# Expert tiles moved into the ends of the Mamba and the Griffin stage

## What was changed

Five expert tiles of each expert phase are computed inside the end of the stage before it. After the ranks of six of the eight steps, `dve_early` counts, for each expert, the tiles that are full already (at least five in all, whatever the tokens, since 1536 tokens leave at most 127 over in each of 8 experts) and makes a table of the first five. Their pieces (`x`, `up`, `h`, `hT`, `down`, `y`, loads and stores) are placed one by one among the last pieces of Mamba and of Griffin, on every engine. The table of the tiles that are left is made at one go (`A`, `B`, `C`) after the last ranks; those stand ahead of the third early tile's product. The last ranks and their scatter stay as they were. `keep_busy` is no longer called in either seam, and TensorE's wait for the experts' weights at the head of the expert phase is gone with the old function. The expert phase starts at tile 5, with tile 4's second half still to do. Both stages and the expert phases now share one set of PSUM banks and one buffer (`shared`), so tiles pass from one block to the next. Griffin's weights are loaded by SyncE's queue, four to a tile, the first four once the sixth tile's rows are normalised, instead of by GpSimd, three to a tile from the first. The bodies of the expert pieces are the same, moved to `moe_stage`.

```diff
+EARLY = 5
+EARLY_STS = NS - 2
...
-    def pe_group(pe):
-        pe.wait_ge(R["cum_done"], after(2 * NS))
+    EARLY_STEPS, EARLY_SIDE, A, B = 12, 17, 26, 31
+    cols = bank[:, first_col:first_col + E]
+    def pe_counts(pe, s, wait_cum, wait_hot, hot):
         pe_wait_bank(pe)
-        pe.matmul(bank[:, 0:E], c["ones"][:, :], r["cum"][:, 0, :], start=True, stop=True).then_inc(counts_ps, 1)
-    def dve_group(v):
-        n = [0]
+        if s == NS - 1:
+            pe.wait_ge(group_step, 1)
+        wait_cum(pe)
+        pe.matmul(cols, c["ones"][:, :], r["cum"][:, 0, :], start=True, stop=False)
+        wait_hot(pe)
+        pe.matmul(cols, c["ones"][:, :], hot[:, 0, :], start=False, stop=False)
+        pe.matmul(cols, c["ones"][:, :], hot[:, 1, :], start=False, stop=True).then_inc(counts_ps, 1)
...
+    def dve_early(v):
+        n = [0]
+        step = stepper(v, n)
         v.wait_ge(counts_ps, 1)
-        step(v.tensor_copy(counts, bank[:, 0:E]))
+        step(v.tensor_copy(so_far, cols))
+        step(v.tensor_tensor(early_over, wide(so_far, 2 * EARLY_STS),
+                             c["thresh"][:, 1:1 + 2 * EARLY_STS].unsqueeze(1).to_broadcast([P, E, 2 * EARLY_STS]), ALU.is_ge))
+        step(v.tensor_reduce(full, early_over, AX.X, ALU.add))
+        step(v.tensor_tensor_scan(full_ends, c["ones"][:, 0:E], full, 0.0, ALU.mult, ALU.add))
+        step(v.tensor_scalar(full_spare, full, -1.0, float(ROOM), ALU.mult, ALU.add))
+        step(v.tensor_tensor(early_past, c["tile_no"][:, 0:EARLY].unsqueeze(2).to_broadcast([P, EARLY, E]), rep(full_ends, EARLY),
+                             ALU.is_ge))
+        step(v.tensor_reduce(early_expert, early_past, AX.X, ALU.add))
+        step(v.tensor_tensor(early_past, early_past, rep(full_spare, EARLY), ALU.mult))
+        step(v.tensor_reduce(early_skip, early_past, AX.X, ALU.add))
+        step(v.tensor_tensor(early_row, early_skip, c["tile_no"][:, 0:EARLY], ALU.add))
+        step(v.tensor_scalar(rows[:, 0:EARLY], early_row, float(P), c["part"][:, :], ALU.mult, ALU.add))
+        step(v.tensor_copy(table[:, 0:EARLY], early_expert[0:1, :]))
+        assert n[0] == EARLY_STEPS
+    def dve_early_side(v):
+        n = [EARLY_STEPS]
+        step = stepper(v, n)
+        step(v.tensor_tensor(before, full_ends, full, ALU.subtract))
+        step(v.tensor_scalar(before, before, float(EARLY), None, ALU.min))
+        step(v.tensor_scalar(taken, full_ends, float(EARLY), None, ALU.min))
+        step(v.tensor_tensor(early, taken, before, ALU.subtract))
+        step(v.tensor_scalar(part_after, early[:, 0:1], float(P), c["part"][:, :], ALU.mult, ALU.add))
+        assert n[0] == EARLY_SIDE
+    def dve_A(v):
+        n = [EARLY_SIDE]
+        step = stepper(v, n)
+        v.wait_ge(counts_ps, 2)
+        step(v.tensor_copy(counts, cols))
+        step(v.tensor_tensor(over, wide(counts, NT), c["thresh"][:, :].unsqueeze(1).to_broadcast([P, E, NT]), ALU.is_gt))
+        step(v.tensor_reduce(need[:, :], over, AX.X, ALU.add))
+        step(v.tensor_tensor(rem, need[:, :], early, ALU.subtract))
+        step(v.tensor_tensor_scan(ends[:, :], c["ones"][:, 0:E], rem, 0.0, ALU.mult, ALU.add))
+        step(v.tensor_scalar(last, ends[:, E - 1:E], -1.0, None, ALU.add))
...
+        assert n[0] == A
...
+    def dve_B(v):
+        n = [A]
+        step = stepper(v, n)
+        step(v.tensor_scalar(tile, c["tile_no"][:, 0:L], last, None, ALU.min))
+        step(v.tensor_tensor(past, tile.unsqueeze(2).to_broadcast([P, L, E]), rep(ends[:, :], L), ALU.is_ge))
...
+        assert n[0] == B
+    def dve_C(v):
+        n = [B]
+        step = stepper(v, n)
+        step(v.tensor_scalar(spare[:, 0:E - 1], spare[:, 0:E - 1], float(ROOM), None, ALU.add))
...
+        step(v.tensor_tensor(rows[:, EARLY:MAXT], row, stop, ALU.min))
+        v.tensor_copy(table[:, EARLY:MAXT], expert[0:1, :])
+        v.tensor_scalar(small_i[:, 0:1], ends[0:1, E - 1:E], float(EARLY), None, ALU.add)
+        v.tensor_scalar(small_i[:, 2:3], last[0:1, :], float(EARLY), None, ALU.add)
+        step(v.tensor_scalar(small_i[:, 1:2], ends[0:1, E - 1:E], 16.0, 16.0 * EARLY, ALU.mult, ALU.add))
...
+            if t == 0 and s == NS - 1:
+                pe_counts(pe, s - 2)
             if t == 0 and s > 1:
                 R3(pe, s - 2)
...
+            if (s, t) == (NS - 1, 1):
+                pe.wait_ge(sz_done, after(NT))
+                M["pe_x"](pe, 0)
+                G["table_made"](pe)
+                pe.wait_ge(xc_done, after(3 * NS))
+                first = M["pe_gate"](pe, 0)
             pe_ygT(pe, s, t)
+            if (s, t) == (NS - 1, 1):
+                pe.wait_ge(M_done, after(NT))
+                pe.wait_ge(bt_done, after(NT))
+                M["pe_gate_up"](pe, 0, first)
             if t == 0 and s:
                 R2(pe, s - 1)
             pe_out(pe, s, t)
         def pe_end(pe):
             R1, R2, R3 = R["pe"]
-            spare = winT[:, 0, 0:512]
+            x, up, hT, down = (M["pe_" + n] for n in "x up hT down".split())
             R3(pe, NS - 2)
-            keep_busy(pe, 3, b[5], c, spare)
+            x(pe, 1)
+            pe.wait_ge(y2_done, after(NT))
+            hT(pe, 0)
+            up(pe, 1)
             R1(pe, NS - 1)
+            pe.wait_ge(S_done, after(NT + 1))
+            down(pe, 0)
             R2(pe, NS - 1)
-            keep_busy(pe, 2, b[5], c, spare)
+            x(pe, 2)
+            hT(pe, 1)
+            pe_counts(pe, NS - 1)
             R3(pe, NS - 1)
-            pe_group(pe)
+            up(pe, 2)
+            down(pe, 1)
+            x(pe, 3)
+            hT(pe, 2)
+            up(pe, 3)
+            down(pe, 2)
+            x(pe, 4)
+            hT(pe, 3)
+            up(pe, 4)
...
+            if not ahead:
+                G["early"](v)
+                M["dve_pick"](v, 0)
+                M["dve_pick_again"](v, 0)
+                G["early_side"](v)
...
         def dve_end(v):
             R0, _, R2, R3 = R["dve"]
+            rows, h, y, hT = (M["dve_" + n] for n in "x h y hT".split())
+            dve_soft(v, 1)
+            rows(v, 1)
+            h(v, 0)
             dve_x(v, NS - 1, 1)
             R0(v, NS - 1)
             R3(v, NS - 2)
             R["dve_shift"](v, NS - 1)
-            dve_soft(v, 1)
-            for piece in (R2, R3):
-                piece(v, NS - 1)
-            dve_group(v)
+            hT(v, 0)
+            rows(v, 2)
+            h(v, 1)
+            y(v, 0)
+            hT(v, 1)
+            R2(v, NS - 1)
+            rows(v, 3)
+            R3(v, NS - 1)
+            G["A"](v)
+            G["B"](v)
+            G["C"](v)
+            h(v, 2)
+            y(v, 1)
+            hT(v, 2)
+            M["dve_norm"](v, 4)
+            h(v, 3)
+            M["dve_pick"](v, 5)
+            hT(v, 3)
+            y(v, 2)
+            h(v, 4)
...
+            if (s, t) == (NS - 1, 1):
+                g_.wait_ge(z_ps, after(NT))
+                M["pool_load"](g_, 0)
             pool_state(g_, s, t)
             pool_y(g_, s, t)
+            if (s, t) == (NS - 1, 1):
+                M["pool_load_again"](g_, 0)
+                M["pool_load"](g_, 1)
...
         def pool_end(g_):
             R0, R2, R3, R4 = R["pool"]
+            load, load_again, store = (M["pool_" + n] for n in "load load_again store".split())
             R2(g_, NS - 2)
+            load(g_, 2)
             R3(g_, NS - 2)
             R0(g_, NS - 1)
             pool_scatter(g_, NS - 2)
+            load(g_, 3)
+            load_again(g_, 1)
+            store(g_, 0)
             R4(g_, NS - 2)
-            for piece in (R2, R3, pool_scatter):
-                piece(g_, NS - 1)
+            R2(g_, NS - 1)
+            load(g_, 4)
+            pool_scatter(g_, NS - 1)
+            load_again(g_, 2)
+            store(g_, 1)
+            g_.wait_ge(r["scattered"]["ra_"], 32 * NS)
+            load(g_, 5)
+            load_again(g_, 3)
+            store(g_, 2)
...
+def moe_phase(nc, r, M, loads=(), taps=None, scales=(), aside=None, then=None):
+    small_i, sems = r["small_i"], M["sems"]
+    xs_done = sems.loop_sems[2]
+    def load_count(e):
+        return e.value_load(small_i[0:1, 0:1], min_val=NT, max_val=NT + E - 1)
+    def load_last(e):
+        return e.value_load(small_i[0:1, 2:3], min_val=NT - 1, max_val=NT + E - 2)
+    def pe_tile(pe, s):
+        M["pe_up"](pe, s)
+        M["pe_x"](pe, s + 1)
+        M["pe_down"](pe, s - 1)
+        M["pe_hT"](pe, s)
+    def act_tile(act, s):
+        M["act_silu"](act, s)
+        M["act_x"](act, s + 1)
+    def dve_tile(v, s):
+        M["dve_x"](v, s + 1)
+        M["dve_h"](v, s)
+        M["dve_y"](v, s - 1)
+        M["dve_hT"](v, s)
+    def pool_tile(g, s):
+        M["pool_load"](g, s + 2)
+        M["pool_load_again"](g, s)
+        M["pool_store"](g, s - 1)
+    with nc.Block() as block:
+        @block.tensor
+        def _(pe):
+            M["pe_x"](pe, EARLY)
+            M["pe_hT"](pe, EARLY - 1)
```

(240 more changed lines are left out.)

295 lines of the change are left out of this document (123 added, 172 removed).

## What the kernel has to compute

```python
x = L0_attn_a_u                                        # (1, 2048, 256)
x = x + mamba(_layernorm(x), ...)                      # 8 heads of 64, state 128, chunks of 32
x = x + ffn(_layernorm(x), router_w, gate_w, up_w, down_w)
x = x + griffin(_layernorm(x), ...)                    # conv, RG-LRU, gated MLP of 768
x = x + ffn(_layernorm(x), router_w, gate_w, up_w, down_w)

def ffn(x, router_w, gate_w, up_w, down_w):            # router (256, 8), gate and up (8, 256, 512), down (8, 512, 256)
    route = sigmoid(x @ router_w)
    best, prob = argmax(route, axis=1), max(route, axis=1)
    out = zeros_like(x)
    for e in range(8):
        h = silu(x @ gate_w[e]) * (x @ up_w[e])
        out += where(best == e, h @ down_w[e], 0)
    return out * prob
```

## The kernel as it stood

| | before |
| --- | --- |
| median of 3 runs | 887.72 us (885.29 to 889.6) |
| the profiled execution | 891.71 us |
| its span in the profile | 890.0 us |
| TensorE matmuls busy | 755.0 us, 85% of the span |
| VectorE, GpSimd, ScalarE busy | 454.6, 385.3, 361.0 us |
| mean granted TensorE clock | 0.928 of full speed |

### One profiled run, no edit

How to read it: one execution, slowest core, us unless ns; L and a number is a source line. 1 busy time by engine, 2 the same in 40 slices (tenths; PEclk the granted TensorE clock), 3 DMA queues, 4 the chain that set the end, 5 groups by cost and what they waited for, 6 DMA issues and landing times. The chain is left out here.

```text
span 890.0 us, 12853 instructions
## 1 busy us (share of the span) xinstructions
PE 755.0 (85%) x3222; PEld 548.8 (62%) x3223; DVE 454.6 (51%) x1221; ACT 361.0 (41%) x763; POOL 385.3 (43%) x560
## 2 busy tenths in 40 slices
PE   2589889989987698899958789999999875999994
PEld 2476666767755345456635578888888663566663
DVE  2824767787675522334424565567565533334442
ACT  1474577777773111112203566446654331111110
POOL 2123457666575246644434232443332212355443
PEclk9967999999998698989999999999999896999998
DMA  7491376795110025322222000000000001122221
GB/s 227 156 304 62 126 205 181 185 243 151 60 60 13 25 78 172 60 61 70 71 66 83 1 0 1 13 12 12 12 1 13 13 12 31 48 68 69 65 66 54
DMA packets 45469, 70.11 MB, mean 79 GB/s; under 512 B 7016, under 2 KB 33008, under 8 KB 45424
## 3 DMA queue, kind: packets, MB, share of 16 engines
q1 hardware_dynamic: 31696, 42.03, 16.2%
q0 software_dynamic: 9088, 25.44, 10.0%
q10 hardware_dynamic: 4640, 2.13, 0.9%
HBM read 42.71 MB, written 26.87 MB: 78 GB/s over the span
## 5 line engine op out<-in xcount | busy, mean ns | idle before, releaser
L1718 PE MATMUL gb<-g_x1nT,g_up_W 128*128 128x256 f32 x384 | 86.5, 382 | 6.0 <-ACT g_x1nT L1818 6.0
L1454 PE MATMUL f_b<-down,f_hT 128*128 x336 | 83.9, 394 | 4.6 <-DVE f_hT L1492 2.6
L1465 ACT ACTIVATE f_sg<-f_b 128x512 f32<-128x512 f32 x42 | 25.1, 597 | 150.2 <-PE f_b L1439 150.2
L1718 PEld LDWEIGHTS gb<-g_x1nT,g_up_W 128*128 128x128 f32 x384 | 71.7, 190 | 17.0 <-ACT g_x1nT L1818 5.7
L1439 PE MATMUL f_b<-gate,f_xT 128*128 x168 | 80.7, 603 | 1.7 <-ACT f_xT L1460 1.1
L1514 POOL DMA_INDIRECT f_xres<-slots_in,f_rows_now x42 | 40.6, 966 | 93.2 <-DVE f_y L1502 90.8
L1439 PE MATMUL f_b<-up,f_xT 128*128 x168 | 78.9, 592 | 0.0
L1454 PEld LDWEIGHTS f_b<-down,f_hT 128*128 128x128 f32 x336 | 62.7, 197 | 14.0 <-issue 6.6
L1488 DVE TENSOR_TENSOR f_h<-f_sg,f_b 128x512 f32<-128x512 f32 x42 | 28.9, 687 | 73.7 <-PE f_b L1439 63.4
L967 DVE SCALAR_TENSOR_TENSOR mb<-xpre,conv_w,mb 128x256 f32<-128x256 f32 x144 | 59.8, 482 | 6.9 <-ACT mb L773 6.7
L1508 POOL DMA_INDIRECT f_xin<-slots_in,f_rows_now x46 | 45.3, 984 | 38.9 <-DVE f_rows_now L1478 17.6
(11 more groups left out here) (346 smaller groups left out, 1618.2 us busy)
## 6 DMA issues: line engine op xcount, KB each, us to landing
slots_in<-zeros SPq DMA_DIRECT2D x16, 1040.0 KB, 9.7
down<-csd SPq DMA_DIRECT2D x16, 512.0 KB, 4.8
gate<-in_L_ffn_gate_w_dram SPq DMA_DIRECT2D x1, 4096.0 KB, 14.6
up<-in_L_ffn_up_w_dram SPq DMA_DIRECT2D x1, 4096.0 KB, 17.5
down<-in_L_ffn_down_w_dram SPq DMA_DIRECT2D x1, 3072.0 KB, 14.5
x<-in_L_attn_a_u_dram ACTq DMA_DIRECT2D x4, 512.0 KB, 6.4
x<-x SPq DMA_DIRECT2D x8, 256.0 KB, 3.9
g_up_W<-in_L_attn_b_up_W_dram POOLq DMA_DIRECT2D x2, 768.0 KB
```

Of the source, the lines that this page charges most:

```text
L1454: last = pe.matmul(b[4][:, 0:D], hT[:, k, :], w["down"][:, bass.ds(ex, 1), k, :].rearrange("p a f -> p (a f)"), start=(k == 0), stop=(k == ...
L1465: act.activation(sg[:, :], b[1][:, :], ACT.Silu).then_inc(sg_done, 1)
L1718: last = pe.matmul(up_banks[f % 3][:, half * ST:(half + 1) * ST], w[name][:, k, f * P:(f + 1) * P], x1nT[:, k, :], start=(k == 0), stop=(k ...
```

## Forecast, written ahead of the run

TensorE was taken to bound the stages beside each seam, and a chain of latencies the seams themselves. Savings of 17 + 18 + 5 = 40 us from 887.7 us gave 848 us, range 832 to 864 us.

## Measured

New time over old: 0.9624, so faster.

| | before | after |
| --- | --- | --- |
| median | 888.66 us (4 runs, 885.29 to 893.67) | 856.17 us (4 runs, 852.37 to 857.74) |
| ratio | 1 | 0.9624, interval 0.9565 to 0.9683 |
| span of the profiled execution | 890.0 us | 855.9 us |
| mean granted TensorE clock | 0.928 | 0.937 |

The changed kernel is faster by 3.8%, some 33 us. The ratios and their intervals are worked out over the single runs, so they differ a little from the quotients of the medians (here 0.9634). The first fence is TensorE's timeline of the kernel after, at Mamba's end (start us, duration us, what runs, idle before it). It answers to the earlier trace rows: L740 is Mamba's output product, L1582 gate and up, L1609 down, L1577 and L1601 the transposes of an expert tile, L219 to L237 the router, L411 to L414 the count.

What follows compares the result with a forecast made beforehand.

Steps and rivals of the forecast that it cites:

- What bounds the seams: At the ends of Mamba and Griffin: a chain of latencies from last product to transpose, gaps of 24.8 and 26.2 us.
- The second seam: Griffin's end into the expert phase: early tiles fill the 26.2 us gap, taking 18 us off.
- The first seam: Mamba's end into the expert phase: early tiles fill the 24.8 us gap, taking 17 us off.
- The weight loads: Griffin's loads in the first expert phase: SyncE's queue frees GpSimd, 5 us counted of 11 us lost, DMA engines still shared.
- the allowance for what the seams would keep: Both stage ends: at most 42 us fillable, 17 and 18 us taken; longer rank chain and block's barrier remain.
- The way to the slower side: Mamba's and Griffin's ends: early tiles delay last steps and ranks beyond each 21 us gap, some 893 us; slower chance 0.03.

## Review

### Why the prediction came out right in the whole, and where a term was off

**The main cause.** The change moved five expert tiles of each expert phase into the ends of Mamba and of Griffin. Its gain is that TensorE computes them while the last ranks, the scatter and the main table are made. The measured outcome is 856.17 us against 888.66, a ratio of 0.9624. With the same five tiles in the same place, but behind the ranks and the table instead of among them, in Griffin's end alone, the kernel took 871.5 us. In both ends it took 888.07 us, 0.9971 of before. So the overlap, with the early fetches that it needs, is nearly the whole gain, and the two ends share it about evenly: taking it away costs 15.3 us in Griffin's end and another 16.6 in Mamba's. The products that nobody used and the old wait for the experts' weights are gone in these two kernels as well, so they do not explain the gain.

**What bounds the seams** was said rightly: a chain of latencies, with 24.8 us after Mamba and 26.2 us after Griffin between the last product and the first expert product. In the changed kernel the first gate product follows Griffin's down product at once (709.12 us, behind a product that starts at 703.84 and takes 5.45), and Mamba's even starts before the last output product.

**The second seam** was put at 18 us. From the start of Griffin's down product to the sixth tile's gate product 60.9 us became 43.7, which is 17.2.

**The first seam** was put at 17 us and was over-estimated. From the start of Mamba's last within-chunk product to the sixth tile's gate product 73.3 us became 53.3, but moving the weight loads alone already made 66.8 of the 73.3, so 13.4 us are the overlap's. In this end TensorE waits 2.2 us for the first tile's rows and 2.2 us for the last ranks, and the gate products behind those waits take 3.78 and 3.76 us instead of 1.98. Only the second of the two is new, as the kernel before waited 2.5 us in the place of the first and ran its output product in 3.78 us behind it.

**The weight loads** were put at 5 us, from 11 us that two slow windows seemed to offer. The kernel before with the loads moved to SyncE's queue, and the small preparations that depend on them moved to later tiles, took 885.55 us beside 890.84: 5.3 us less. The reason given was that the bytes still share the DMA engines with the tiles' transfers. VectorE's waits agree with it: those for fetched rows fell from 16.2 to 3.8 us, those for the stored result rose from 4.8 to 25.3.

**The step that failed** is the allowance for what the seams would keep. The prediction took 35 of at most 42 us and named the barrier of the new block without a price. The overlap gained 13.4 us in the first of these two stretches and 17.2 in the second, 30.6 us in all, and another 3.6 us are lost just behind them. The new block now stands in the middle of a stream of tiles. From the fifth gate product to the sixth it takes 9.5 us after Mamba and 8.7 after Griffin, where a tile in full flow takes 5.8. The sixth tile then runs its gate products at the low clock (3.42 and 3.37 us instead of 1.9), so that the step to the seventh takes 7.6 us. That is (9.5 - 5.8) + (8.7 - 5.8) + 2 x 1.8 = 10.2 us at the two passages. The sum with measured terms is 13.4 + 17.2 - 3.6 + 5.3 = 32.3 us against a measured 32.5, where 40 had been forecast: the first seam brought 3.6 us less than its term and the second 0.8 less, and the 3.6 us behind them had no term. That this sum fits so closely is partly luck, as its terms come from single profiled executions and from medians of different sets of runs. Between the two profiled executions alone (890.0 and 855.9 us) the two stretches gained 20.0 and 17.2 us, and 3.1 us were lost outside them: 1.3 ahead of the first, 0.2 between the two and 1.6 behind the second. The 856.17 us lie within the forecast 832 to 864, but 8 us above its likeliest value.

The windows show the granted clock over such a passage (busy us and count of PE, PEld, DVE, ACT and POOL, granted clock, DMA share, GB/s). The kernel after, just before, at and behind Mamba's end:

```profile
324.00:330.00 6.00, 5.88 (x23) 3.50 (x22) 1.89 (x5) 0.98 (x2) 2.95 (x3) 1.00 0.20 57
332.00:338.00 6.00, 4.29 (x11) 2.13 (x12) 2.15 (x8) 0.38 (x1) 3.04 (x4) 0.75 0.25 66
338.00:342.00 4.00, 4.00 (x18) 2.59 (x17) 0.69 (x1) 0.98 (x2) 0.99 (x1) 0.95 0.13 36
```

The same passage with five unused products in front of it:

```profile
332.00:338.00 6.00, 4.43 (x15) 2.24 (x16) 2.15 (x8) 0.98 (x2) 3.05 (x4) 1.00 0.25 66
```

After a wait of 2.3 and one of 0.93 us the mean clock was 0.75 of 2.4 GHz, so part of that window ran at 1.2 GHz, the gate products at 3.42 us among it; with the products put in, it stayed at 1.00. The Trainium skill's page "TensorE: Matmul & The Clock Gate", section "HAM oscillation — how this bites in real kernels", tells that a wait for data between bursts of matmuls lets the clock fall, so that the next burst starts slow. The 0.75 here, and the 1.00 with the wait filled, agree with that.

Waits of this size did not lower the clock every time. The changed kernel at Griffin's end waited 1.61 and 0.86 us there, and the kernel with the five tiles behind the ranks and the table in Griffin's end 1.60 and 0.86 us. The same windows of the two, in this order:

```profile
746.00:752.00 6.00, 5.14 (x13) 2.36 (x13) 1.49 (x4) 0.98 (x2) 3.65 (x5) 0.72 0.24 66
764.00:770.00 6.00, 4.36 (x14) 2.21 (x15) 2.16 (x8) 0.98 (x2) 3.05 (x4) 1.00 0.23 65
```

The gate products took 3.37 us in the first and 1.98 in the second. Why the clock fell in only one of them stays open.

**The way to the slower side**, early tiles that hold up the last ranks, happened only in a small measure. In Mamba's end the last count came at 309.1 us instead of 303.45, because TensorE and VectorE do tile pieces between the router's steps. Counted from the start of Mamba's last within-chunk product that is 4.4 us later. It held TensorE up only a little: TensorE waited 2.2 us for the last ranks there, and 2.5 us in Griffin's end for the tile whose product VectorE put behind the table.

### What to carry to other kernels

When a stage ends in a chain of latencies that only decides the last part of the next stage's work, find the part that is certain earlier (here, tiles that are already full) and place its pieces between the steps of the chain. Order is everything: the same pieces behind the chain, though in the same block, gained nothing (888 us against 856). Price the block's end separately, since it now stands between two busy tiles. Here it made 5.8 us from tile to tile into 9.5 and 8.7, and the lower clock behind it cost another 1.8 us each time.

### What the runs showed of the hardware that was not expected

- Moving 20 loads from GpSimd's queue to SyncE's saved 5.3 us and did not end the waits for the tiles' indirect transfers. VectorE's waits moved from the fetch (16.2 to 3.8 us) to the store (4.8 to 25.3 us).
- After a wait of 2.3 us and one of 0.93 behind it four gate products took 3.42 us instead of 1.98. After waits of 1.6 and 0.86 us they took 3.37 us in one kernel and 1.98 in another. Ten unused matmuls ahead of it, 4.46 us long, kept the clock at 1.00 and cost more than it gave: the passage took 12.4 us instead of 9.5.
